# Counting search masks with ones as weights, in three groups of 32 output columns

**Profiler page.** The page is one execution under the profiler, slowest core; times in us unless marked ns, Lnnn a source line. Parts: engine busy times, 40 slices in busy tenths (PEclk is TensorE's granted clock), DMA queues, the critical chain, the costliest instruction groups (busy, mean ns, idle before and its releaser), DMA issues.

```text
span 621.7 us, 12838 instructions
## 1 busy us (share of the span) xinstructions
PE 557.7 (90%) x5102; PEld 486.2 (78%) x5102; DVE 445.8 (72%) x1183; ACT 270.5 (44%) x563; POOL 137.1 (22%) x147
## 2 busy tenths in 40 slices
PE   5699999799899869998989898997899958899997
PEld 4579888687766658887778798887789858789987
DVE  3877688879774865547973588767896945998873
ACT  3345556442335764743412535442334211645351
POOL 0223332210010100000003766853000002435220
PEclk9969999999898988869998999999999977899999
DMA  8940000000100003000018000000020000131201
GB/s 283 413 146 2 1 3 1 4 1 1 39 31 1 2 1 88 2 1 2 2 48 357 1 2 2 0 2 1 2 69 2 3 2 1 67 136 69 69 0 35
DMA packets 8394, 29.36 MB, mean 47 GB/s; under 512 B 1808, under 2 KB 3472, under 8 KB 6032
## 3 DMA queue, kind: packets, MB, share of 16 engines
q1 hardware_dynamic: 8336, 28.55, 12.6%
HBM read 28.02 MB, written 0.52 MB: 46 GB/s over the span
## 4 chain that ended last, share of the span: by engine, by line
PE 72%; DVE 18%; ACT 5%; issue 4%; DMA 0%; SPq 0%; DVEq 0%; ACTq 0%
PE psum L548 20%; PE psum L529 15%; PE psum L589 7%; PE psum L647 6%; PE psum L632 5%; PE psum L575 4%; PE psum L560 4%; DVE RC L1456 3%; PE psum L539 3%; PE psum L619 3%; PE psum L716 1%; ACT RC L1038 1%; DVE PR L1554 1%; PE psum L520 1%; DVE PR L1831 1%
## 5 line engine op out<-in xcount | busy, mean ns | idle before, releaser
L1038 ACT ACTIVATE RC<-BIG,nbias 128x2048 bf16<-128x2048 uint16 x31 | 62.0, 2000 | 30.6 <-DVE nbias L1404 26.9
L1456 DVE TENSOR_SCALAR RC<-BIG,cand 128x2048 bf16<-128x2048 uint16 x93 | 64.5, 749 | 0.0
L1971 POOL TENSOR_TENSOR KQV<-FV,hmask 128x256 f32<-128x256 f32 (+1 forms) x32 | 28.7, 922 | 142.6 <-DVE FV L1631 142.6
L560 PEld LDWEIGHTS psum<-onesb,RC 128*128 128x128 bf16 x1488 | 43.2, 96 | 16.1 <-issue 8.6
L647 PE MATMUL psum<-KQV 128*128 128x256 f32 x192 | 52.7, 401 | 1.8 <-issue 1.8
L560 PE MATMUL psum<-onesb,RC 128*128 128x1 bf16 x1488 | 45.1, 163 | 7.9 <-DVE RC L1456 6.4
L1074 ACT ACTIVATE PR<-PR,nmx 128x256 f32<-128x256 f32 x64 | 32.0, 500 | 42.1 <-DVE nmx L1559 42.1
L1944 DVE TENSOR_TENSOR BIG_r<-RC,BIG_r 128x512 fp32r<-128x512 f32 x32 | 45.0, 1454 | 6.1 <-ACT BIG_r L1290 5.9
L1982 POOL TENSOR_SCALAR BIG<-ident,rinv 128x128 f32<-128x128 f32 x64 | 37.9, 605 | 33.9 <-DVE rinv L1536 33.0
L647 PEld LDWEIGHTS psum<-KQV 128*128 128x128 f32 x192 | 34.2, 196 | 6.9 <-issue 3.9
L2016 POOL TENSOR_TENSOR CTX_r<-RA,CTX_r 128x2048 fp32r<-128x2048 f32 x3 | 13.8, 4594 | 108.7 <-DVE CTX_r L1357 108.7
(11 more groups left out here) (264 smaller groups left out, 1326.6 us busy)
## 6 DMA issues: line engine op xcount, KB each, us to landing
RA<-in_fw SPq DMA_DIRECT2D x8, 1024.0 KB, 4.8
RC<-in_ffn_w SPq DMA_DIRECT2D x2, 1024.0 KB, 11.4
RA<-in_lin_w SPq DMA_DIRECT2D x2, 1024.0 KB, 18.2
CTX<-in_ctx SPq DMA_DIRECT2D x1, 1792.0 KB, 16.0
rows<-in_rows SPq DMA_DIRECT2D x1, 1674.0 KB, 7.0
RB<-in_mask SPq DMA_DIRECT2D x2, 512.0 KB, 5.6
RC<-in_eq_w SPq DMA_DIRECT2D x1, 1024.0 KB, 4.9
RC<-in_ek_w SPq DMA_DIRECT2D x1, 1024.0 KB, 7.0
```

What stands on the lines that cost most here:

```text
L560: ins = pe.matmul(ps[:, q:q + 1], smask[:, q, i * P:(i + 1) * P], onesb[:], start=(i == 0), stop=(i == 15))
L1038: act.activation(smask[:, 0, :], KEY[:, 0, :], ACT.Sign, bias=nbias[:], accum_out=signs[:])\
L1456: dve.tensor_scalar(smask[:, q, :], key(q, phase), cand[:, q:q + 1], None, ALU.is_lt)\
```

**Starting point.**

| what | value |
|---|---|
| median of 3 runs | 622.72 us (618.02 to 623.38) |
| the profiled execution | 623.9 us, span 621.7 us |
| granted TensorE clock, mean | 0.947 of full speed |
| TensorE matmul busy | 557.7 us (90%), 5102 instructions |
| TensorE weight load busy | 486.2 us (78%) |
| VectorE busy | 445.8 us (72%), 1183 instructions |
| ScalarE busy | 270.5 us (44%) |

**Computes.**

```python
def _perturb_attractive(w, scale=SCALE, sparsity=SPARSITY):
    a = jnp.abs(w)
    flat = a.ravel()
    n = flat.shape[0]
    k = max(1, int(n * sparsity / 2))
    s = jnp.sort(flat)
    thr_bot = s[k - 1]
    thr_top = s[n - k]
    tier = jnp.where(a >= thr_top, -1.0, jnp.where(a <= thr_bot, 1.0, 0.0))
    return w + scale * w * tier
```

**Patch.** The masks become the moving operand of the count, 512 columns at a time, and a 128x32 block of ones the weights; mask q goes to the PSUM rows 32q-32 to 32q-1, each of which then holds the same column sums. VectorE adds up each row and multiplies by 1/32 into the column of its mask, by a table `share` that is zero elsewhere. The wait for the masks is one wait for the third.

```diff
-    onesb = sb("onesb", [P, 1], BF16)
+    onesb = sb("onesb", [P, 32], BF16)
+    share = sb("share", [P, 4])
+    sum3 = sb("sum3", [P, 1])
@@ TensorE, search()
-                for q in range(1, 4):
-                    pe.wait_ge(S("smask_ready"), 3 * s + q)
-                    for i in range(16):
-                        ins = pe.matmul(ps[:, q:q + 1], smask[:, q, i * P:(i + 1) * P], onesb[:],
-                                        start=(i == 0), stop=(i == 15))
+                pe.wait_ge(S("smask_ready"), 3 * s + 3)
+                for i in range(4):
+                    for q in range(1, 4):
+                        ins = pe.matmul(ps[32 * q - 32:32 * q, :], onesb[:], smask[:, q, i * 512:(i + 1) * 512],
+                                        start=(i == 0), stop=(i == 3))
                 ins.then_inc(filled(("cnt", s)), 1)
@@ VectorE, search()
                 ps = finished(dve, ("cnt", s))
-                dve.tensor_copy(cnt[:, 1:4], ps[:, 1:4]).then_inc(taken(("cnt", s)), 1)
+                link(dve.tensor_reduce(sum3[0:96, :], ps[0:96, :], AX.X, ALU.add))
+                dve.tensor_scalar(cnt[0:96, 1:4], share[0:96, 1:4], sum3[0:96, 0:1], None, ALU.mult)\
+                   .then_inc(taken(("cnt", s)), 1)
@@ VectorE, at the start
+        dve.memset(cnt[:], 0.0)
+        link(dve.memset(share[:], 0.0))
+        for q in range(1, 4):
+            ins = dve.memset(share[32 * q - 32:32 * q, q:q + 1], 1.0 / 32)
+        link(ins)
```

**Outcome.** The kernel now needs 2.2% more time.

| | median | runs | profiled execution, span | PE clock, mean | PE busy | DVE busy |
|---|---|---|---|---|---|---|
| before | 620.63 us | 618.02 to 623.38 (4) | 623.9, 621.7 us | 0.947 | 557.7 us | 445.8 us |
| after | 634.60 us | 633.00 to 635.13 (4) | 634.67, 632.4 us | 0.953 | 545.8 us | 469.9 us |

The ratio is 1.0218, 95% interval 1.0172 to 1.0265: 14 us slower. TensorE is busy 12 us less, VectorE 24 us more.

The account below looks back on a forecast made before the run. TensorE was taken to set the pace in the threshold search (30 to 290 us). Shorter counts -4.5, long batches +5, later start +2.5 and exposed row sum about +1 came to net about +4: 626 us, range 617 to 638.

Parts of the forecast that it names:

- the likeliest of the three outcomes by its chances: Whole kernel: within 1% 0.44, slower by over 1% 0.38, faster by over 1% 0.18.
- That the three column groups run side by side: TensorE's count: 4 x 0.22 = 0.9 us, 0.3 less than now; rival, serially 2.6 us, chance 5%.
- What the row sum costs VectorE: VectorE, each round: row sum 0.69 us and scaling 0.15 replace a 0.15 copy; 22 us more work in all.
- How much of it shows: Row sum on the chain: +5 us in the last four attention batches, about +1 in retention and expert stages; elsewhere hidden.
- The later start: Retention and expert stages: TensorE starts after the third mask, 0.9 us follow and not 0.55; 7 x 0.35 = +2.5 us.
- The gain of the new count: Threshold search: about 15 counts lie whole on the chain, each 0.3 us shorter, -4.5 us.
- The forecast's own way to clearly slower: Row sum exposed wherever VectorE is nearly full: 17 x (0.7 + 0.35) = 18 us less 3 saved, giving 638 us.

**Why the forecast of 626 us was right in direction and short in size.**

The main cause of the 14 us is the row sum over 512 PSUM columns on VectorE, 0.68 us in each of 31 rounds, with the scaling behind it. It was shown from both sides. In the changed kernel, with the row sum left out and one small instruction of 0.15 us in place of it and its scaling (so that one column of each mask stands for all), the time was 622.06 us in place of 634.60. In the kernel of before, with a row sum of that size and a small instruction of 0.22 us in place of the copy, it was 632.85 us in place of 619.39. The rest of the change, the new count on TensorE with its single wait, came to 2.7 us with an interval that reaches zero (ratio 0.9990 to 1.0057).

These are medians. The profiled execution of the kernel of before was a long one (623.9 us), and by the spans of the profiles the change costs 10.7 us, the row sum in the kernel of before 8.9, and the new count with its single wait gains 1.0. Between the two kernels with the new count it makes little difference: 12.5 us by the medians, 11.7 by the spans.

The measured 634.60 us lie inside the forecast range of 617 to 638, near its end, while the likeliest of the three outcomes by its chances, within 1%, did not come. The forecast went out from 622.72 us (with 4 us more 626.7, given as 626).

- **That the three column groups run side by side: right.** The forecast took 0.9 us for a count; it is 0.97 us in the chain, where 48 matmuls took 1.18. The Trainium skill, TensorEngine Tiling (Array Packing), section Key Properties, says that different tiles of the array can load weights and multiply in parallel; by that rule this count should be far under its serial length, and the trace agrees: 0.97 us for 12 matmuls of 512 columns is 81 ns each, where a one-pass matmul of 256 columns at full width took 124 ns.
- **What the row sum costs VectorE: right in size.** 0.68 us against the forecast 0.69; the scaling took 0.26 and not 0.15, so VectorE's added work was 24 us and not 22. The Trainium skill, VectorE: DVE Perf Modes, section Rules for kernel authors, has it that a `tensor_reduce` on a hot path is the slowest operation of the engine and runs at its base rate. Here a plain copy of 512 f32 columns from PSUM took 684 ns, so at this size the row sum, 682 ns (676 from SBUF), was no slower than a copy.
- **How much of it shows: this step failed.** The forecast charged 5 us in the four long batches and 1 us in the retention, and had TensorE's other jobs hide the rest ("Elsewhere TensorE has other jobs between a count and its total, which hide the row sum"), 6 us of 22. It was 12.5 us in the changed kernel and 9 to 13.5 us in the old one. By the stage times, the changed kernel against the one without the row sum: 2.0 us in the long batches, 1.1 in the short ones, 1.8 in the FFN, 5.0 in the retention, 0.2 in the expert stage, and 1.8 up to the first total, where the search also began 1.4 us later. So the long batches, which the forecast took to be the place of the loss, held less than half of what it gave them, and the retention five times as much. The hiding looked only at TensorE waiting for the total. But with the row sum moved behind the signal, so that TensorE waited 1.0 us for counts and not 7.2, the time was still 631.64 us: the row sum delays VectorE's next job as well, and in the retention that job is on the chain. A part may come by way of the clock: the profiled kernel with the row sum had a mean granted clock of 0.953 over 632.4 us, the one without it 0.959 over 620.7, which is 59 and 51 us at the lower of the two levels; the 8 us between them can make up at most 4 us, an estimate, and this was not isolated.
- **The later start: mis-sized, and covered by another error.** The forecast gave 7 rounds x 0.35 = 2.5 us. The step was 0.57 us (from 0.60 to 1.17 us behind the masks), and it took the rounds from the chain of before, which has 7 of them; with the single wait the chain passes from the masks into a count 13 times. With the old count and the single wait alone the kernel took 636.69 us, 17.3 us more than before by the medians and 12.7 by the spans of the profiles; 14 such rounds x 0.88 us (from 0.60 to 1.48 us behind the masks) are 12.
- **The gain of the new count: mis-sized too.** 4.5 us were forecast, from whole counts alone. With the wait alike, the new count is 14.6 us faster than the old (622.06 against 636.69 us). Part is its length, 1.04 against 1.34 us behind the masks and 0.97 against 1.18 elsewhere, about 31 x 0.25 = 8 us, an estimate. Most of the difference lies in the retention (6.2 us), the expert stage (4.2) and the long batches (3.8), where the granted clock was 0.95, 0.96 and 0.96 with the new count and 0.86, 0.84 and 0.86 with the old. In the expert stage it was 0.96 in both kernels with the new count and 0.82 to 0.86 in the four with the old one. That the clock is the reason for the rest was not isolated.
- Wait and gain nearly cancelled (17.3 - 14.6 = 2.7 us), where the forecast had +2.5 - 4.5 = -2. Both terms were short by far, and their sum missed by 5 us (by the spans, 12.7 - 13.7 = -1.0 us, it did not miss by much); the row sum's exposure missed by another 7. That the two errors nearly cancelled is luck.
- **The forecast's own way to clearly slower came nearest.** It exposed the row sum in 17 rounds (12 us), added 17 x 0.35 = 6 us of later start, took off 3 and gave 638 us. The row sum came to 12.5 us and the rest to 2.7, though at other places and by larger terms than these.

The Trainium skill, TensorEngine Tiling (Array Packing), also warns in its section Performance Considerations that tiling speeds up TensorE but not the evacuation of PSUM, and that after a fourfold speedup the copy out of PSUM may become the bottleneck. The trace agrees in kind: TensorE's busy time fell by 12 us and VectorE's rose by 24, and without the row sum that empties the bank the loss was gone. But the count here became only 0.2 us shorter on the chain, and it was the evacuation itself that grew, from 0.15 us to 0.94.

**What to carry to other kernels.**

When work moves to an engine that serves a loop, don't ask only whether somebody waits for the moved piece; ask what that engine does next in its own order and whether that is on the chain. A count that starts with the first of three inputs hides two thirds of its length behind them, so merging the waits is to be priced as a change of its own, and with the chain that it makes, not with the one before: in the old count it cost 13 to 17 us. To keep the gain of column groups, the evacuation must stay as small as it was; without the row sum the change was neutral with the single wait. The new count with the three waits kept was not run, so whether it would gain is open.

**What the runs showed of the hardware.**

- Twelve 128x32 by 512-column bf16 matmuls in three column groups took 0.97 us until the next group could start. Behind 25 of the 31 such counts the next weight load came 0.42 us after the end of the count's last load; behind the 48 old matmuls there was no such gap (1.47 us of loads from 238.52, the next at 239.91). The Trainium skill, TensorEngine Tiling (Array Packing), states in Key Properties that a change of tiling mode drains TensorE; the gap agrees with it, though it may also be the tail of the last 512 columns, and no run tells these apart.
- In the expert stage the granted clock was lower in the kernel whose TensorE was busy longer: 36.4 us busy of 38.5 went with 0.82, and 31.7 of 38.5 with 0.96. The levels are 1.2 and 2.4 GHz, so 0.82 means about a third of the stage at the lower one. In the first case TensorE spent its counts on one-column matmuls, in the second on 512-column ones; the two went together, and no run shows that one is the cause of the other.
- A single wait of TensorE for an input costs its start too: 0.14 us from the end of the mask to the first matmul, where 0.05 us stood between the third mask and the last third when TensorE was at work already.
